# Attention products with the probabilities as stationary operand, in a loop by single steps

## Chip, cores and metric

One Trainium2 chip, the same program on its 8 cores. Each core computes 256 of the 2048 rows of the output. The metric is the device time in microseconds of the slowest core. One execution was profiled; its span goes from the first to the last instruction of the core that is shown.

## The reference

All in float32, for x of shape 1 x 2048 x 128:

```python
x = x + 0.5 * ffn(layernorm(x), w_gate, w_up, w_down)
x = x + attention(layernorm(x))
x = x + 0.5 * ffn(layernorm(x), w_gate, w_up, w_down)

# attention: 16 heads of 64
q = z @ wq @ fcq_w + fcq_b; k = z @ wk @ fck_w + fck_b; v = z @ wv @ fcv_w + fcv_b
attn = softmax(einsum('bihd,bjhd->bhij', q, k) / 8)
return einsum('bhij,bjhd->bihd', attn, v).reshape(b, n, 1024) @ fco_w + fco_b
# ffn: (silu(x @ wg.T) * (x @ wu.T)) @ wd.T, weights int32 / 127, hidden 384
```

## The kernel before, in words

**Fold.** The head matrices are folded, so that all 16 heads share one set of keys (`KK`, `K1`) and one set of 64-wide values (`TT`), and each head has its own queries (`QQ`, with what rounding to float16 leaves in `QL`) and its own output matrix (`GG`). Values are kept in two float16 parts, high and low, side by side in `TT`.

**Blocks, steps, units.** A block is 512 columns of queries: 256 rows of a core times 2 heads. There are 8 blocks. A block takes 8 steps, so there are 64 steps; a step t handles two tiles of 128 keys. For each step TensorE (PE) computes the scores transposed (keys on the partitions, 512 queries in the free dimension): four matmuls of 512 columns, L1333 and L1334, into one of two pairs of PSUM banks `S`. ScalarE (ACT) reads these twice through the exponential, once rounded to float16 (`Ph`, L763), once in float32 (`Pf` in `work`, L773). GpSimd (POOL) subtracts the two and writes the low part `Pl` in float16 (`remainder`, L569). `Pf` has two buffers, so ACT's L773 of step t waits for POOL's L569 of step t - 2. `Ph` and `Pl` are rings of 6 (`RING`).

**Products.** The probabilities are the moving operand, 512 columns each. `products_hi` (L1380) multiplies both parts of the values (128 stationary columns) with `Ph` into bank `UB`, 2 matmuls a step. `products_lo_and_sums` does 8 matmuls a step that each fill 32 columns of the array: the high values with `Pl` (L1404, twice for each key tile), and a matrix of ones with `Ph` and with `Pl` (L1407) into bank `SUMB`, for the denominators. Four of them lie beside each other in the array.

**Maxima.** The exponentials need a bound on each query's scores. It is found ahead, in untransposed score tiles (L1139, or in pairs of halves, L1147), 16 units for each block, each reduced by VectorE (DVE) with L887. They go through two PSUM banks (`job_banks`); PE waits on `job_free` before it fills a bank again. When the 16 units of a block are done, DVE folds them, POOL splits the shift into two float16 parts (`split_shifts`, L638 to L640), and SyncE moves these with 4 DMAs (L490) into two rows of `QL`. `scores(8g)` waits for them. From step 52 on no unit is left, and DVE takes half of each remainder from POOL (`SHARED`, L1041); from step 54 on it also rounds `Ph` in each even step (`ROUNDED_LATE`, L1038).

**Order.** Every engine runs a list written out by hand. The loop goes by double cycles of 4 steps. PE's list in one: scores(t), scores(t+1), two `products_hi` of the steps t-2 and t-1, scores(t+2), `products_hi`, scores(t+3), `products_hi`, then `products_lo_and_sums` of four steps in a row, with units of maxima in the named slots between them (`UNIT_SLOTS`), and at a block's end `out`.

**Block's end.** ACT copies `UB` (L784), DVE copies `SUMB` (L1047), SyncE moves the sums with 4 DMAs (`moved_sums`, L500), PE multiplies with `GG` (`out`, four float32 matmuls, L1362), and DVE adds the sums and inverts them (L1024, L1025) and adds the four products to X, each scaled (L999). After the last block the sums go through a transpose on PE (L1354) and L990 and L992.

**Before and after the loop** come the first FFN, the projections and `G` (the fold into `GG`), and then the last norm and FFN (`AFTER`), which the change leaves as they are but for `G`.

## Time and profile before

| what | us |
|---|---|
| median of 3 runs | 234.93 (234.3 to 235.86) |
| span of the profiled execution, slowest core | 231.7 |
| spans of the 8 cores | 230.7 to 231.7 |
| busy: PE, DVE, ACT, POOL | 215.7, 157.3, 180.8, 169.2 |
| the loop's part, from the first exponential to the last product (64.7 to 217.9 on the span) | 153.2 |

Engines: PE is TensorE's matmuls, PEld its weight loads, SP is SyncE. In the tables below "busy" is the union of the instructions' times on one engine. Matmuls are pipelined: one of 512 columns is shown as 0.38 us long, but the next starts 0.22 us after it, so the pace is the distance of the starts. In a row of the timeline "x24" means 24 instructions merged, and the time is that from the first start to the last end. A float32 matmul has two records, a float16 matmul one.

### The profile page before, as it was taken

How to read it: one execution, taken by the hardware profiler on the slowest of the kernel's cores; microseconds unless marked ns; L12 is line 12 of the kernel's file. 1: busy time of each engine (PE TensorE's matmuls, PEld its weight loads, DVE VectorE, ACT ScalarE, POOL GpSimd, SP SyncE). 2: the span in 40 equal slices, each digit the busy share in tenths (PEclk: the TensorE clock that was granted, in tenths of full speed). 3: DMA queues.
4: the chain of work that ended last, by engine and by line, in shares of the span. 5: the costliest groups of instructions: out<-in, count | busy, mean ns of one | idle time of the engine just before them, and what ended most of it. 6: DMA issues, size and time to landing. Idle time of an engine off the chain costs nothing.

```text
span 231.7 us, 4400 instructions; the slowest of 8 cores (230.7 to 231.7 us)
## 1 busy us (share of the span) xinstructions
PE 215.7 (93%) x1544; PEld 112.2 (48%) x1544; DVE 157.3 (68%) x364; ACT 180.8 (78%) x247; POOL 169.2 (73%) x157
## 2 busy tenths in 40 slices
PE   7789899999899989999999999999999999999774
PEld 7757467657533333443453453353345334434463
DVE  2389985999876837676864955856685456767552
ACT  3189869888889788789969969978996997888301
POOL 6436485271969987999889898898988987875210
DMA  5880000122100000000000000000000000000000
GB/s 138 218 178 4 0 3 3 34 57 59 24 14 0 0 3 1 0 0 4 1 0 3 1 0 3 0 5 2 0 2 3 0 1 0 3 2 3 0 0 23
DMA packets 15239, 4.59 MB, mean 20 GB/s; under 512 B 9241, under 2 KB 15026, under 8 KB 15218
## 3 DMA queue, kind: packets, MB, share of 16 engines
q1 hardware_dynamic: 14274, 3.73, 8.4%
q10 hardware_dynamic: 944, 0.59, 0.9%
q8 instruction: 12, 0.20, 0.4%
q14 instruction: 9, 0.07, 0.1%
HBM read 3.09 MB, written 0.13 MB: 14 GB/s over the span
## 4 chain that ended last, share of the span: by engine, by line
PE 50%; POOL 14%; DVE 11%; ACT 8%; issue 8%; DMA 5%; SPq 2%; POOLq 0%; DVEq 0%; ACTq 0%
POOL Pl L569 13%; PE banks L1404 8%; PE banks L1333 5%; DVE pm L887 5%; PE banks L1334 5%; PE banks L1380 4%; PE banks L1139 4%; PE banks L1132 4%; ACT work L773 4%; PE banks L1212 4%; DMA X<-in_z 3%; PE banks L1111 3%; PE banks L1362 2%; ACT Ph L763 2%; PE banks L1147 2%
## 5 line engine op out<-in xcount | busy, mean ns | idle before, releaser
L569 POOL TENSOR_TENSOR Pl<-work,Ph 128x1024 f16<-128x1024 f32 (+1 forms) x63 | 126.0, 2024 | 18.0 <-ACT work L773 13.6
L887 DVE TENSOR_REDUCE pm<-banks 128x1 f32<-128x512 f32 x128 | 83.1, 686 | 32.5 <-PE banks L1147 20.9
L763 ACT ACTIVATE Ph<-banks,scales 128x1024 f16<-128x1024 f32 x59 | 66.6, 1130 | 15.7 <-PE banks L1334 15.7
L773 ACT ACTIVATE work<-banks,scales 128x1024 f32<-128x1024 f32 x63 | 71.3, 1132 | 4.6 <-POOL Pl L569 2.9
L1333 PE MATMUL banks<-QQ,KK 128*128 128x512 f16 x128 | 48.7, 381 | 4.3 <-DMA QL<-shift_parts 1.6
L1334 PE MATMUL banks<-QL,K 66*128 66x512 f16 x128 | 48.6, 380 | 0.0
L1380 PE MATMUL banks<-Ph,TT 128*128 128x512 f16 x128 | 37.2, 378 | 0.3 <-DVE Ph L1038 0.3
L1139 PE MATMUL banks<-KK,QQ 128*128 128x512 f16 x90 | 32.9, 380 | 1.2 <-DVE pm L887 0.5
L1404 PE MATMUL banks<-Pl,TT 128*32 128x512 f16 x256 | 31.0, 381 | 0.6 <-POOL Pl L569 0.6
L1407 PE MATMUL banks<-Ph,ones 128*32 128x512 f16 x128 | 30.9, 381 | 0.0
L1407 PE MATMUL banks<-Pl,ones 128*32 128x512 f16 x128 | 30.9, 381 | 0.0
L1333 PEld LDWEIGHTS banks<-QQ,KK 128*128 128x128 f16 x128 | 12.6, 98 | 24.4 <-ACT work L773 7.1
L1380 PEld LDWEIGHTS banks<-Ph,TT 128*128 128x128 f16 x128 | 12.4, 97 | 15.0 <-ACT work L770 0.7
L1404 PEld LDWEIGHTS banks<-Pl,TT 128*32 128x32 f16 x256 | 11.2, 96 | 15.9 <-issue 4.4
L1334 PEld LDWEIGHTS banks<-QL,K 66*128 66x128 f16 x128 | 12.5, 98 | 11.3
L1139 PEld LDWEIGHTS banks<-KK,QQ 128*128 128x128 f16 x90 | 8.9, 100 | 16.6 <-DVE pm L887 8.3
L999 DVE SCALAR_TENSOR_TENSOR X<-banks,rsum,X 128x128 f32<-128x128 f32 x32 | 9.8, 346 | 10.5 <-PE banks L1362 10.2
L1414 PE MATMUL banks<-ident 128*128 128x128 f32 x90 | 13.6, 308 | 1.5 <-POOL ident L518 1.5
L1414 PEld LDWEIGHTS banks<-ident 128*128 128x128 f32 x90 | 12.6, 221 | 2.0 <-POOL ident L518 1.5
L817 DVE BATCH_NORM_STATS2 stats<-X 128x6 f32<-128x128 f32 x34 | 7.4, 279 | 7.2 <-DMA X<-in_z 7.2
L1041 DVE TENSOR_TENSOR Pl<-work,Ph 128x512 f16<-128x512 f32 x11 | 8.7, 794 | 5.0 <-ACT work L773 4.8
L1407 PEld LDWEIGHTS banks<-Ph,ones 128*32 128x32 f16 x128 | 10.8, 96 | 0.0
(169 smaller groups left out, 305.9 us busy)
## 6 DMA issues: line engine op xcount, KB each, us to landing
X<-in_z SPq DMA_DIRECT2D x4, 256.0 KB, 7.7
fo_u<-in_fco_w SPq DMA_DIRECT2D x1, 512.0 KB
QQ<-QQ SPq DMA_DIRECT2D x16, 32.0 KB, 1.9
QL<-shift_parts SPq DMA_DIRECT2D x28, 0.5 KB, 2.1
moved_sums<-fo_u SPq DMA_DIRECT2D x28, 1.0 KB, 2.0
fq<-in_fcq_w SPq DMA_DIRECT2D x1, 256.0 KB, 3.9
fk<-in_fck_w SPq DMA_DIRECT2D x1, 256.0 KB, 4.6
fv<-in_fcv_w SPq DMA_DIRECT2D x1, 256.0 KB, 5.2
```

The source lines that it names most:

```text
L569: nc.gpsimd.tensor_tensor(Pl[:, t % RING, part], Pf[:, t % 2, part], Ph[:, t % RING, part], ALU.subtract).then_inc(lo_ready, 1)
L763: nc.scalar.activation(Ph[:, t % RING, :].rearrange("p (k q) -> p k q", k=KPS), scores, ACT.Exp, scale=scales[:, 2:3])
L773: nc.scalar.activation(Pf[:, t % 2, :].rearrange("p (k q) -> p k q", k=KPS), scores, ACT.Exp, scale=scales[:, 2:3]).then_inc(exp_done, 1)
L887: return nc.vector.reduce_max(pm[:, block_ % 2, tile, chunk:chunk + 1], full, AXX)
L999: last = nc.vector.scalar_tensor_tensor(X[:, u, :], full[:, P * q:P * (q + 1)], rsum[:, q:q + 1], X[:, u, :], ALU.mult, ALU.add)
L1139: return nc.tensor.matmul(full, every(QQ, QB * block_ + first_of(tile)), KK[:, tokens(chunk)], start=True, stop=True)
L1333: nc.tensor.matmul(S[t % 2][:, k, :], KK[:, keys], QQ[:, tokens(g)], start=True, stop=False)
L1334: last = nc.tensor.matmul(S[t % 2][:, k, :], K1[0:SCORE_ROWS, keys], QL[0:SCORE_ROWS, tokens(g)], start=False, stop=True)
L1380: nc.tensor.matmul(UB, TT[:, KPS * js + k, :, :].rearrange("p a d -> p (a d)"), Ph[:, s % RING, QB * k:QB * (k + 1)], start=js == 0 and k ...
L1404: nc.tensor.matmul(UB[rows, :], TT[:, KPS * js + k, 0, rows], lo, start=False, stop=final, skip_group_check=True)
L1407: last = nc.tensor.matmul(SUMB[32 * n:32 * (n + 1), :], ones16[:, :], part, start=first, stop=final)
L1414: nc.tensor.matmul(bank[:, 0:P], ident[:, :], ident[:, :], start=True, stop=True)
```

## The change

- **Products.** Each tile of 128 queries x 128 keys of the probabilities is now the stationary operand, and the values are the moving one. For each of the 8 tiles of a step there are three matmuls: `Ph` with high values and a column of ones (65 columns), `Ph` with low values (64), `Pl` with high values and ones (65). They are summed in one bank, `UB`, as four groups of 65 columns, queries on the partitions; column 64 of each group is the denominator. That is 24 matmuls of 64 or 65 columns a step in the place of 2 + 8 of 512. `SUMB` isn't needed; its bank becomes a third one for maxima and output.
- **Loop by steps.** The double cycles and slots go. In step t PE does one half of scores(t), a unit, the other half, one half of the products of step t - 4 (`LAG`), a unit, the other half. The first four steps of the loop have three units. Units are all done by step 50, so `SHARED` begins at step 51.
- **Block's end.** DVE inverts the denominators, which stand in `UB`, and scales (`normalise_products`); PE transposes the result (`turn`, two float32 transposes), DVE copies it, PE multiplies with `GG`, now two matmuls of 128 rows for the pair of heads (`out`), and DVE adds to X in one instruction. ACT's copy, the 28 DMAs of sums and the transpose of sums go. The first products of the next block wait for `u_normalised`.
- **Fold.** `G` has 2 fills of a bank instead of 4; `fvT` is zeroed and filled by halves; `K_below` with its 4 DMAs goes.

`split_shifts` on POOL, the exponentials and the remainders stay as they are.

```diff
-CYCLES = STEPS // 2
-CPB = SPB // 2
 RING = 6
+LAG = 4
+SUM_COLUMN = 2 * DK
+VALUE_STRIDE = 2 * DK + 2
 SPLIT = (1,2)
 H_RING = 4
...
-
-    first, end = (AHEAD + UNITS_PER_CYCLE * c + min((c + 1) // 2, CATCH_UP) for c in (cycle - 1, cycle))
-    return [divmod(n, UNITS) for n in range(first, end) if n < BLOCKS * UNITS]
+def units_before(step):
+
+    steps = step - EARLY
+    return min(AHEAD + UNITS_PER_STEP * steps + min(steps, CATCH_UP), BLOCKS * UNITS)
+
+
+def units_of(step):
+
+    return [divmod(n, UNITS) for n in range(units_before(step), units_before(step + 1))]
 
 
...
-def jobs_of(cycle):
-
-    return maxima_behind(cycle, *UNIT_SLOTS) + products_due(cycle)
-
-
-JOBS = [job for cycle in DOUBLE_CYCLES for job in jobs_of(cycle)] + [("out", BLOCKS - 1), ("sums", BLOCKS - 1)]
+def block_before(step):
+
+    g, j = divmod(step - LAG - 1, SPB)
+    return g if j == SPB - 1 and g >= 0 else None
+
+
+def turned_at(step):
+
+    return block_before(step)
+
+
+def out_at(step):
+
+    return block_before(step - 1)
+
+
+def jobs_of(step):
+
+    jobs = [("max", unit) for unit in units_of(step)]
+    if turned_at(step) is not None:
+        jobs.append(("turn", turned_at(step)))
+    if out_at(step) is not None:
+        jobs.append(("out", out_at(step)))
+    return jobs
+
...
-        U, sums = fo_u[:, 0:QB], fo_u[DK:P, QB:2 * QB]
+        U = fo_u[:, 0:OWN].rearrange("p (s a d) -> p s a d", s=2, a=2)
+        UT = fo_u[:, OWN:2 * OWN]
...
         S = [banks[:, 0:2, :], banks[:, 2:4, :]]
         UB, SUMB = banks[:, 6, :], banks[:, 7, :]
-        job_banks = [banks[:, 4, :], banks[:, 5, :]]
+        products = UB.rearrange("p (q c) -> p q c", q=TPB)
+        job_banks = [banks[:, 4, :], banks[:, 5, :], banks[:, 7, :]]
...
-            fill(nc.gpsimd.memset(ones16[:, :], 1.0), 6)
+            fill(nc.gpsimd.memset(TT[:, :, SUM_COLUMN:SUM_COLUMN + 1], 1.0), 6)
             fill(nc.gpsimd.memset(fkT[:, :, :], 0.0), 7)
             fill(nc.gpsimd.memset(tallest[:, :], 0.0), 8)
+            fill(nc.gpsimd.memset(fvT[:, :, :, :], 0.0), 9)
...
 
-            def copy_products(g):
-
-                act.wait_ge(product_done, SPB * (g + 1))
-                if g == BLOCKS - 1:
-                    for a in range(2):
-                        own = slice(OWN * a, OWN * (a + 1))
-                        nc.scalar.copy(U[:, own], UB[:, own]).then_inc(u_copied, 1)
-                    return
-                nc.scalar.copy(U, UB).then_inc(u_copied, 1)
...
+            for t in range(EARLY, STEPS):
+                probabilities(t)
...
+                full = job_banks[JOB_INDEX[kind, n] % len(job_banks)]
+                dve.wait_ge(job_full, JOB_INDEX[kind, n] + 1)
                 if kind == "max":
-                    dve.wait_ge(job_full, JOB_INDEX[kind, n] + 1)
                     last = maximum(*n, full)
+                elif kind == "turn":
+                    last = nc.vector.tensor_copy(UT, full[:, 0:OWN])
                 elif kind == "out":
-
-                    dve.wait_ge(sums_moved, SUM_MOVES * (n + 1))
-                    link(nc.vector.reduce_sum(qsum[:, :], moved_sums[:, :, :].rearrange("p r t -> p t r"), AXX))
-                    link(nc.vector.reciprocal(rsum[:, :], qsum[:, :]))
                     if n == 0:
                         dve.wait_ge(x_biased, OWN_TILES)
-                    dve.wait_ge(job_full, JOB_INDEX[kind, n] + 1)
-                    last = add_products(full)
+                    last = nc.vector.tensor_tensor(X[:, 0:OWN_TILES, :], full[:, 0:OWN].rearrange(
+                        "p (u e) -> p u e", u=OWN_TILES), X[:, 0:OWN_TILES, :], ALU.add)
                 last.then_inc(job_free, 1)
 
...
+            def normalise_products(g):
 
                 dve.wait_ge(product_done, SPB * (g + 1))
-                nc.vector.tensor_copy(sums, SUMB[DK:P, :]).then_inc(sums_copied, 1)
+                if g >= 1:
+
+                    dve.wait_ge(job_free, JOB_INDEX["turn", g - 1] + 1)
+                nc.vector.reciprocal(rsum[:, :], products[:, :, DK]).then_inc(sums_inverted, 1)
+                dve.wait_ge(sums_inverted, g + 1)
+                nc.vector.tensor_tensor(U.rearrange("p s a d -> p a s d"), products[:, :, 0:DK].rearrange(
+                    "p (a s) d -> p a s d", a=2), rsum[:, :].rearrange("p (a s) -> p a s", a=2).unsqueeze(3).to_broadcast(
+                        [P, 2, 2, DK]), ALU.mult).then_inc(u_normalised, 1)
 
             for what, i in VECTOR_BEFORE:
                 around(what, i)
+
             def unit_job(unit):
...
+            for t in range(EARLY, STEPS):
+                if turned_at(t) is not None:
+                    normalise_products(turned_at(t))
+                if t - 2 in SHARED:
+                    lo_share(t - 2)
+                for unit in units_of(t):
                     unit_job(unit)
-                for _, unit in maxima_behind(cycle, *UNIT_SLOTS[1:6]):
...
                     wait_emptied(pe, "fvT", 0)
                     pe.wait_ge(fc_in["fo"], 16 * 2)
-                    other = give(what, i + 1)
-                    for k in range(4):
-                        for a, to in enumerate((full, other)):
-                            h = 8 * (i // 2) + 2 * k + a
-                            done = last if k or a else None
-                            last = nc.tensor.matmul(to[:, P * k:P * (k + 1)],
-                                                    fvT[half(a), h // 2, :, :].rearrange("p a d -> p (a d)"),
-                                                    fo[half(a), h // 2, :], start=True, stop=True)
-                    done.then_inc(gen_full[bank_and_use(what, i)[0]], 1)
-                    last.then_inc(gen_full[bank_and_use(what, i + 1)[0]], 1)
-                    return
+                    for k in range(TPB):
+                        pair = TPB * i + k
+                        last = nc.tensor.matmul(full[:, P * k:P * (k + 1)],
+                                                fvT[:, pair, :, :].rearrange("p a d -> p (a d)"), fo[:, pair, :],
+                                                start=True, stop=True)
                 last.then_inc(gen_full[bank_and_use(what, i)[0]], 1)
 
-            def scores(t):
+            def scores_may_begin(t):
                 g, j = divmod(t, SPB)
                 if t == 0:
...
+            def score_half(t, k):
+                g, j = divmod(t, SPB)
+                tile = KPS * j + k
+                keys = slice(P * tile, P * (tile + 1))
+                nc.tensor.matmul(S[t % 2][:, k, :], KK[:, keys], QQ[:, tokens(g)], start=True, stop=False)
+                last = nc.tensor.matmul(S[t % 2][:, k, :], K1[0:SCORE_ROWS, keys],
+                                        QL[0:SCORE_ROWS, tokens(g)], start=False, stop=True)
+                if k == KPS - 1:
+                    last.then_inc(scores_ready, 1)
...
+            def products_may_begin(s):
+                g, js = divmod(s, SPB)
                 if s == 0:
                     pe.wait_ge(gen_free[2], last_uses(TENSOR_BEFORE)[2])
                     for b in range(NTB):
                         wait_emptied(pe, "V", b)
+                    pe.wait_ge(const_ready, 6)
+                if js == 0 and g >= 1:
+
+                    pe.wait_ge(u_normalised, g)
                 pe.wait_ge(exp_done, s + 1)
                 if s in ROUNDED_LATE:
                     pe.wait_ge(rounded, ROUNDED_LATE.index(s) + 1)
-                if js == 0 and s >= SPB:
...
+            def products_of(s, k):
+
+                js = s % SPB
+                if s == STEPS - 1:
+                    pe.wait_ge(lo_share_ready, len(SHARED) + k)
+                first, final = js == 0 and k == 0, js == SPB - 1 and k == KPS - 1
+                tile = KPS * js + k
+                for q in range(TPB):
+                    at = QB * k + P * q
+                    high, low = Ph[:, s % RING, at:at + P], Pl[:, s % RING, at:at + P]
+                    high_values, low_values = TT[:, tile, DK:SUM_COLUMN + 1], TT[:, tile, 0:DK]
+                    nc.tensor.matmul(products[:, q, 0:DK + 1], high, high_values, start=first and q == 0, stop=False,
+                                     skip_group_check=True)
+                    nc.tensor.matmul(products[:, q, 0:DK], high, low_values, start=False, stop=False,
+                                     skip_group_check=True)
+                    last = nc.tensor.matmul(products[:, q, 0:DK + 1], low, high_values, start=False, stop=final,
+                                            skip_group_check=True)
+                if k == KPS - 1:
+                    last.then_inc(product_done, 1)
 
...
+            for t in range(EARLY, STEPS):
+                s, units = t - LAG, units_of(t)
+                scores_may_begin(t)
+                score_half(t, 0)
+                for unit in units[:1]:
+                    job("max", unit)
+                score_half(t, 1)
+                for unit in units[1:-1]:
+                    job("max", unit)
+                if s >= 0:
+                    products_may_begin(s)
+                    products_of(s, 0)
+                for unit in units[1:][-1:]:
+                    job("max", unit)
+                if s >= 0:
+                    products_of(s, 1)
+                if turned_at(t) is not None:
+                    job("turn", turned_at(t))
+                if out_at(t) is not None:
+                    job("out", out_at(t))
+            for s in range(STEPS - LAG, STEPS):
+                if s == STEPS - 1:
+                    keep_warm(gate_banks[0], WARM_WAIT)
+                products_may_begin(s)
+                for k in range(KPS):
+                    products_of(s, k)
+            job("turn", BLOCKS - 1)
+            job("out", BLOCKS - 1)
             keep_warm(SUMB, WARM_END)
             pe.wait_ge(job_free, len(JOBS))
```

What moves on PE in the steady part of the loop. Before, in one double cycle, from the first product matmuls on (L1139 and L1147 are units; the last three rows come eight times):

```order
L1380 MATMUL banks<-Ph,TT 128x512 x2
L1139 MATMUL banks<-KK,QQ 128x512
L1333 MATMUL banks<-QQ,KK 128x512
L1334 MATMUL banks<-QL,K1 128x512
L1333 MATMUL banks<-QQ,KK 128x512
L1334 MATMUL banks<-QL,K1 128x512
L1380 MATMUL banks<-Ph,TT 128x512 x2
L1147 MATMUL banks<-KK,QQ 128x512
L1147 MATMUL banks<-K_below,QQ 128x512
L1404 MATMUL banks<-Pl,TT 32x512 x2
L1407 MATMUL banks<-Ph,ones16 32x512
L1407 MATMUL banks<-Pl,ones16 32x512
```

After, one step up to the first of its eight tiles (L1234 and L1235 are the scores, L1053 a unit; the last three rows come eight times, with another unit behind the fourth):

```order
L1234 MATMUL banks<-QQ,KK 128x512
L1235 MATMUL banks<-QL,K1 128x512
L1053 MATMUL banks<-KK,QQ 128x512
L1234 MATMUL banks<-QQ,KK 128x512
L1235 MATMUL banks<-QL,K1 128x512
L1299 MATMUL banks<-TT,Ph 128x65
L1301 MATMUL banks<-TT,Ph 128x64
L1303 MATMUL banks<-TT,Pl 128x65
```

The remainders and sums, which were collected behind four steps, follow each step's scores now, and no matmul uses a part of the array.

What moves on DVE behind a block's end. Before (L887 is a unit, L1047 the copy of the next block's sums):

```order
L1024 TENSOR_REDUCE qsum<-moved_sums 128x4
L1025 RECIPROCAL rsum<-qsum 128x4
L999 SCALAR_TENSOR_TENSOR X<-banks,rsum,X 128x128 x4
L887 TENSOR_REDUCE pm<-banks 128x1 x9
L1047 COPY fo_u<-banks 64x512
L887 TENSOR_REDUCE pm<-banks 128x1 x3
L859 TENSOR_REDUCE tops<-pm 128x4
```

After (L835 is a unit, L978 and L980 are `normalise_products`, L952 the copy of the turned result, L956 the sum into X):

```order
L978 RECIPROCAL rsum<-banks 128x4
L980 TENSOR_TENSOR fo_u<-banks,rsum 128x2x2x64
L835 TENSOR_REDUCE pm<-banks 128x1 x2
L952 COPY fo_u<-banks 128x256
L835 TENSOR_REDUCE pm<-banks 128x1 x2
L956 TENSOR_TENSOR X<-banks,X 128x256
L835 TENSOR_REDUCE pm<-banks 128x1 x11
```

The reduction and inversion of moved denominators and four scaled sums became two instructions ahead of a step's units, one behind them, and one a step later.

## Rows read from the trace of the kernel before

**Rows 1.** Cores: span and mean granted clock of the slowest core.

```profile
core 1: 231.7 us, clock 1.000
```

**Rows 2.** Windows: start, phase before block 1, middle, tail, end, and one block.

```profile
core 1: us, PE busy (x) PEld busy (x) DVE busy (x) ACT busy (x) POOL busy (x), PEclk, DMA share, GB/s
64.70:85.39 20.69, 18.71 (x111) 7.31 (x113) 14.00 (x24) 18.53 (x19) 18.14 (x14) 1.00 0.03 4
85.39:189.89 104.50, 102.24 (x739) 43.12 (x738) 70.31 (x142) 90.89 (x93) 94.41 (x60) 1.00 0.03 2
189.89:217.86 27.97, 26.80 (x220) 11.62 (x219) 18.19 (x32) 20.15 (x22) 19.70 (x16) 1.00 0.03 2
...
137.89:157.17 19.28, 18.92 (x137) 8.03 (x136) 12.79 (x27) 16.80 (x18) 17.36 (x12) 1.00 0.04 3
```

**Rows 3.** Timeline of ACT at the start of a block's middle.

```profile
157.17 1.12 ACT L763 ACTIVATE Ph<-banks,scales 128x1024 f16<-128x1024 f32 x1 [1.95 <-PE banks L1334]
```

**Rows 4.** Timeline of POOL: remainders in a block's middle and in the tail.

```profile
140.09 8.39 POOL L569 TENSOR_TENSOR Pl<-work,Ph 128x1024 f16<-128x1024 f32 x4 [1.06 <-ACT work L773]
149.26 4.21 POOL L569 TENSOR_TENSOR Pl<-work,Ph 128x1024 f16<-128x1024 f32 x2 [0.78 <-ACT work L773]
...
193.07 2.27 POOL L569 TENSOR_TENSOR Pl<-work,Ph 128x512 f16<-128x512 f32 x2
197.14 3.19 POOL L569 TENSOR_TENSOR Pl<-work,Ph 128x512 f16<-128x512 f32 x2 [1.79 <-ACT work L773]
201.00 3.19 POOL L569 TENSOR_TENSOR Pl<-work,Ph 128x512 f16<-128x512 f32 x2 [0.68 <-PE banks L1407]
```

**Rows 5.** Chain of waits, 512-column matmuls; timeline of PE, use of array parts.

```profile
30.63 1.73 PE banks L1132 x8
...
104.95 0.39 PE L1147 MATMUL banks<-KK,QQ 64*128 64x512 f16 x1
...
105.27 0.39 PE L1404 MATMUL banks<-Pl,TT 128*32 128x512 f16 x2
```

**Rows 6.** Timeline of PE: runs of short matmuls (stationary, moving, type).

```profile
34.60 1.50 PE L1212 MATMUL banks<-w_down,work 128*128 128x128 f16 x24
...
39.19 2.84 PE L1212 MATMUL banks<-w_down_t,work 128*128 128x128 f32 x24
...
51.64 1.10 PE L1257 MATMUL banks<-wv_scaled,X1T 128*128 128x64 f32 x8
```

**Rows 7.** Groups of weight loads by form: busy us, mean ns of one.

```profile
L1380 PEld LDWEIGHTS banks<-Ph,TT 128*128 128x128 f16 x128 | 12.4, 97 | 15.0 <-ACT work L770 0.7
...
L1257 PEld LDWEIGHTS banks<-wv_scaled,X1T 128*128 128x128 f32 x32 | 4.0, 192 | 1.3 <-issue 1.2
...
L1240 PEld LDWEIGHTS banks<-fkT,fqT 128*65 128x65 f32 x16 | 1.9, 138 | 0.3
```

**Rows 8.** Windows: the densest stretch of PE instructions.

```profile
199.79:201.34 1.55, 1.55 (x33) 0.76 (x32) 1.32 (x2) 1.55 (x3) 0.87 (x2) 1.00 0.00 0
```

**Rows 9.** Timeline of the last block's end, and two small operations behind it.

```profile
217.86 0.65 ACT L782 COPY fo_u<-banks 128x256 f32<-128x256 f32 x2 [4.04 <-PE banks L1407]
...
218.38 1.18 PE L1362 MATMUL banks<-GG,fo_u 128*128 128x128 f32 x8 [0.57 <-ACT fo_u L782]
...
220.41 0.18 DVE L992 RECIPROCAL rsum<-qsum 128x4 f32<-128x4 f32 x1
220.63 1.25 DVE L999 SCALAR_TENSOR_TENSOR X<-banks,rsum,X 128x128 f32<-128x128 f32 x4
...
224.59 0.41 PE L1111 MATMUL banks<-ident,XN 128*128 128x128 f32 x2 [1.32 <-DVE XN L826]
...
225.52 0.43 DVE L883 TENSOR_TENSOR XTL<-banks,XT 128x256 f16<-128x256 f32 x1 [1.07 <-ACT XT L697]
```

**Rows 10.** Timeline of POOL near the start of the program.

```profile
3.98 0.96 POOL L524 MEMSET fkT<- 128x1040 f32 x1
```

285 lines of the change are left out of this document (48 added, 237 removed), and 2 rows, old and new, of the table SCALAR_BEFORE.

## The prediction

> **What bounds the kernel now.** I read the cores first, to see whether one die is throttled: the slowest core has a span of 231.7 us at a granted clock of 1.000, the level of 2.4 GHz [rows 1]. The median of the runs shown is 234.93, so 3.2 us lie around the span; I make the sum against the span and add them.
>
> Second, the windows. The stretch from POOL's step 8 to its step 51 takes 104.50 us, in which no engine is busy all the time but PE: 102.24, against POOL 94.41, ACT 90.89, DVE 70.31 [rows 2]. One block in it repeats every 19.27 us, with PE 18.9, POOL 17.36, ACT 16.80 and DVE 12.8 busy [rows 2]. Busy PE is no measure of full PE, so I count its work by the pace of starts: eight matmuls of 512 columns take 1.73 us in the chain of waits, 0.216 each [rows 5]. A block has 32 score matmuls, 16 for the high products and 16 groups of four beside each other, which is 64 x 0.216 = 13.8 us; its 16 units are up to 3.5 more, and four float32 matmuls with GG 0.9. That is 18.2 at most, and at each change between the full array and parts of it 0.1 is lost: L1147 to L1404 is 0.32 where 0.22 is due [rows 5]. So PE is nearly full, and its order is coarse: remainders and sums of four steps stand in a row in front of the next scores, and there ACT idles 1.95 us until scores come [rows 3], and POOL 1.06 and 0.78 until ACT has the next exponential [rows 4]. Nobody is the bound by work alone; PE by its work plus its order sets the 19.27.
>
> Third, POOL's timeline, for the floor under that: four remainders take 8.39 us with the last one 2.13 long, so they follow each other at 2.09 [rows 4]. ACT needs about 16.15 a block without its copy (16.80 less the 0.65 that a copy of this size takes at 217.86 [rows 9]). If PE gets out of the way, POOL is next: 17.36 a block, and 94.41 over the whole stretch.
>
> **The change, part by part.**
>
> *Products.* What goes from PE per step are 2 + 2 places of 0.216 = 0.86 us. What comes are 24 matmuls of 64 or 65 columns, each with a weight load of its own. Call the pace of such a pair X. No row shows it, so I bound it. From above: 24 pairs of 128 x 128 in float16 take 1.50 us, of which the last one is 0.22 long, so (1.50 - 0.22) / 23 = 56 ns [rows 6]. From below: the pace goes with the columns, 216 ns for 512 and 56 for 128, a line of 0.417 ns a column plus 2.3, which gives 29.5 for 65. Which end holds depends on whether the load hides. Float32 speaks against the change: 24 pairs with 128 moving columns follow at (2.84 - 0.28) / 23 = 111 ns, and with 64 moving columns at (1.10 - 0.28) / 7 = 118 [rows 6]. Half the columns bought nothing there, so the load set the pace. But those loads are shown 192 ns long, one of 65 float32 columns 138, and the float16 load 97 [rows 7]. From 138 to 192 are 63 columns, 0.86 ns each; so 82 of every load is latency, 110 the float32 load's own work, and only about 15 the float16 load's. 15 is less than 29.5, so I take X = 30 and keep 56 as the other end. Feeding the instructions is a second risk: the densest stretch has 65 in 1.55 us, 24 ns each [rows 8]; a step after has about 60 in 2.1 us, 35 each on average, but 48 of them in 0.72 us, which must have been queued ahead.
>
> With X = 30 a block costs PE 48 x 0.216 = 10.4 for scores and units, 192 x 0.030 = 5.8, 0.7 for `turn` and `out` (two transposes, and four records where eight take 1.18 now [rows 9]), and no more changes to parts of the array: 16.9. The wait that is added, `u_normalised`, has the first products of a block behind it, and behind these all of PE's step. DVE needs 0.2 + 0.43 for it (reciprocal, and 256 columns from a bank [rows 9]), while PE does five matmuls, 1.08, so it is hidden unless DVE is still in the unit before; I take 0.2. PE: 17.1, below POOL's 17.36. Order no longer holds back scores either: they stand first in each step.
>
> *The stretch to step 51.* Floor 94.41 [rows 2]. PE at 17.1 and POOL at 17.36 are so close that in-order waits will cost something; I take 0.35 a block, 1.9 in all: 96.3 in the place of 104.50, **-8.2**. The stretch before, 64.70 to 85.39, is left as it is: POOL is busy 18.14 of its 20.69 already [rows 2], and step 8 waits for the shifts behind POOL's split, which doesn't move.
>
> *Step 51.* Half of its remainder goes to DVE: 2.09 becomes 1.13, as 2.27 for two halves shows [rows 4]; **-1.0**. DVE, busy 70 of 104 us in the stretch [rows 2], has the room.
>
> *Tail.* Pairs of steps follow POOL and ACT at about 4.0 us (193.07, 197.14, 201.00 [rows 4]): exponential, rounding on DVE, remainder, with Pf free again only then. PE's work falls from 2 x 1.73 to 2 x 1.58 and isn't in that circle. DVE's waits for `turn` and `out` stand at other places; **0**, give or take 1.5.
>
> *The last block's end.* Before, from the copy at 217.86 to the last sum, 220.63 + 1.25 = 221.88: 4.0 us [rows 9]. After: reciprocal 0.2, scaling 0.43, two transposes 0.41 (L1111 in [rows 9]), copy 0.43, four records of matmul 0.65 (about half of the eight), addition 0.43, and 0.3 for the handing on: 2.85. With one matmul of 512 columns less ahead of it: **-1.2**.
>
> *Cost nothing:* the added zeroing on POOL at the start (like the one of 0.96 us [rows 10]; the first norms wait for the loads of X), one more small copy for `fvT` on ACT, two `G` less (ACT had slack there, DVE sets the first scores), 32 DMAs less on SyncE. What hides the first two is the wait for loads and for DVE's maxima; without it they would cost 1 us. If SyncE's shorter list brings the first shifts earlier, up to 1 us is gained.
>
> Sum: 231.7 - 8.2 - 1.0 - 1.2 = 221.3; with 3.2 around it **224.5**.
>
> [...]
>
> **The rivals.**
>
> *A pair between the ends (X about 40), or PE's waits eat the gain.* Then a block is 10.4 + 192 x 0.040 + 0.7 + 0.2 = 19.0, 0.3 less than now, and 5.4 blocks give -1.6; with the -1.0 and -1.2 that is 227.9 + 3.2 = 231.1. For it: no row has such short pairs, and the queue must feed 48 instructions at 15 ns. Against: the load's own 15 ns fits beside the 30.
>
> *The pair keeps its price (slower).* If fewer than 128 columns don't make a pair cheaper than 56 ns, since load or issue sets the pace, as it does for float32 [rows 6], a block on PE is 10.4 + 10.7 + 0.9 = 22.0, 2.7 more than now; over 5.4 blocks +14.6. In the tail two steps then cost 2 x (0.86 + 1.34) = 4.4 where 4.0 is the pace: +2.4. 231.7 + 14.6 + 2.4 - 1.0 - 0.5 = 247.2, + 3.2 = 250.4. It decides from X = 42 on, where a block equals 19.27.
>
> *The change works on PE, but DVE or POOL take it back*: POOL slower beside DVE's new operations, which read and write the same memory. For it: half remainders beside DVE take 3.19 for two in the tail, where the first two took 2.27 [rows 4]. Against: DVE adds only three operations of 0.43 to a block. It would give 226 to 229, within the forecast's own side.
>
> **How the numbers follow.** Forecast, with all that keeps a block between 17.4 and 18.4 (the third rival's 0.05 is in it): 0.60, and its own range is 221.5 to 229. The small gain, 229 to 235: 0.16. The pair that keeps its price, 236 to 254: 0.20. Something better than the floor I read, below 221: 0.04. A difference of 1% is about what a measurement of this kernel can tell from no change. Faster by over 1% (below 232.6): 0.72; within: 0.08; slower: 0.20. The range must reach into the slower case until no more than 2 in 10 is left out: X = 48 gives a block of 20.5, +6.7, and with the rest about 239. So 220.5 to 240.
>
> **What would show each step.** The starts of the matmuls of 65 columns: 28 to 32 ns apart if the load hides; 45 or 56 if not, and then everything else is wrong. The period of a block: 17.4 to 18.0, POOL's remainders without idle time, ACT waiting for POOL and not for scores. PE's waits on DVE at a block's start under 0.5. The end from the last product to X complete 2.85. The forecast is wrong if PE still is what ACT waits for, or if POOL's remainders have become longer than 2.13.

## The result and the profile after

The change takes 225.3 us in the median (224.97 to 225.73, 4 runs) where the kernel before took 234.62 beside it; the ratio is 0.961, with a 95% interval of 0.957 to 0.965. The forecast was 224.5. The profiled execution took 224.97, its slowest core 222.9. In four of the experiments below one execution had cores of a die at a lower granted clock and was 6 to 12% longer; the ratios leave it out, the medians don't.

The cores first. Before, they lay within 1.0 us of each other and near full clock; now they are 3 us apart, and the three slowest (cores 3, 4 and 6, 222.1 to 222.9 us) are the three with the lowest granted clock, 0.985.

```profile
core 1: 219.9 us, clock 0.992
...
core 5: 220.0 us, clock 1.000
core 6: 222.9 us, clock 0.985
core 7: 220.5 us, clock 1.000
```

The windows of core 6, the slowest: POOL's step 0 to 8, 8 to 51, 51 to the last products, and the end. They are cut where [rows 2] are, but for the first, which begins there at the first exponential, 2.3 us ahead of POOL's step 0. The last row is one block of the second stretch. The columns are the same as there (length, then PE, PEld, DVE, ACT and POOL busy, granted clock, DMA share, GB/s).

```profile
66.52:87.30 20.78, 16.99 (x169) 9.02 (x169) 13.96 (x25) 16.33 (x16) 17.33 (x11) 0.87 0.02 2
87.30:183.64 96.34, 95.59 (x1351) 61.55 (x1350) 67.57 (x126) 91.38 (x87) 94.09 (x60) 0.99 0.02 2
183.64:210.11 26.47, 22.89 (x417) 17.12 (x415) 17.71 (x24) 20.58 (x22) 19.53 (x16) 1.00 0.02 3
210.11:222.90 12.79, 8.17 (x65) 7.01 (x64) 4.82 (x15) 1.47 (x4) 0.96 (x2) 1.00 0.04 10
...
116.88:134.27 17.39, 17.38 (x248) 11.26 (x247) 12.60 (x24) 16.87 (x17) 17.31 (x13) 1.00 0.03 2
```

A block is 17.39 us where it was 19.27 [rows 2], and POOL is busy for 17.31 of it: the floor that the prediction read, with nothing on top. But the first row was not foreseen. It is 2.4 us longer than before, where the same distance was 85.39 - 67.00 = 18.4, and its clock is 0.87.

PE's timeline shows the pairs. The triples of four tiles, half a step's products, come in 0.36 us:

```profile
76.58 0.19 PE L1299 MATMUL banks<-TT,Ph 128*128 128x65 f16 x1
76.61 0.19 PE L1301 MATMUL banks<-TT,Ph 128*128 128x64 f16 x1
76.64 0.19 PE L1303 MATMUL banks<-TT,Pl 128*128 128x65 f16 x1
76.67 0.19 PE L1299 MATMUL banks<-TT,Ph 128*128 128x65 f16 x1
...
76.94 0.38 PE L1053 MATMUL banks<-KK,QQ 128*128 128x512 f16 x1
...
82.75 0.61 PE L1234 MATMUL banks<-QQ,KK 128*128 128x512 f16 x1 [3.04 <-DMA QL<-shift_parts]
```

From 76.58 to 76.94 are twelve pairs, 30 ns each. The reader should look at the starts: a record is shown 0.19 long, but the next starts 0.03 behind it. The last row is what went wrong elsewhere. PE stands idle for 3.04 us in front of the first scores of block 1, until the DMAs bring the shifts, and its next matmuls take 0.61 to 0.63 instead of 0.38, because the clock has fallen to 0.50, the lower level of 1.2 GHz. The windows of core 6 show that:

```profile
81.00:83.00 2.00, 0.24 (x1) 0.13 (x2) 0.00 (x0) 0.00 (x0) 2.00 (x2) 0.71 0.01 0
83.00:85.00 2.00, 2.00 (x8) 0.74 (x7) 0.69 (x1) 0.00 (x0) 0.93 (x1) 0.50 0.00 0
85.00:87.00 2.00, 2.00 (x27) 1.47 (x26) 0.69 (x1) 1.90 (x2) 0.00 (x0) 0.50 0.00 0
87.00:89.00 2.00, 2.00 (x15) 0.90 (x14) 0.69 (x1) 0.32 (x2) 1.70 (x1) 0.58 0.00 0
```

POOL's timeline on core 6 shows what it costs there:

```profile
87.30 2.13 POOL L531 TENSOR_TENSOR Pl<-work,Ph 128x1024 f16<-128x1024 f32 x1 [3.37 <-ACT work L736]
91.10 4.22 POOL L531 TENSOR_TENSOR Pl<-work,Ph 128x1024 f16<-128x1024 f32 x2 [1.67 <-ACT work L736]
...
99.52 16.75 POOL L531 TENSOR_TENSOR Pl<-work,Ph 128x1024 f16<-128x1024 f32 x8
```

From step 12 (99.52) on POOL has no idle time. Up to there core 6 needs 33.0 us from its step 0, core 5, whose clock stayed at 1.00 although PE waited 2.7 us there too, 29.9; before, all eight needed 30.1.

The end of the last block, in order of time:

```profile
209.92 0.19 PE L1303 MATMUL banks<-TT,Pl 128*128 128x65 f16 x1
210.15 0.18 DVE L978 RECIPROCAL rsum<-banks 128x4 f32<-128x4 f32 x1 [1.51 <-PE banks L1303]
210.37 0.42 DVE L980 TENSOR_TENSOR fo_u<-banks,rsum 128x256 f32<-128x256 f32 x1
210.94 0.41 PE L1025 MATMUL banks<-ident,fo_u 128*128 128x128 f32 x2 [0.82 <-DVE fo_u L980]
211.38 0.42 DVE L952 COPY fo_u<-banks 128x256 f32<-128x256 f32 x1 [0.59 <-PE banks L1025]
211.96 0.71 PE L1266 MATMUL banks<-GG,fo_u 128*128 128x128 f32 x4 [0.61 <-DVE fo_u L952]
...
212.70 0.42 DVE L956 TENSOR_TENSOR X<-banks,X 128x256 f32<-128x256 f32 x1 [0.89 <-PE banks L1266]
```

From the reciprocal to the last sum are 213.12 - 210.15 = 2.97 us, where 4.02 stood [rows 9].

The span as a sum, core 6 against core 1 before: start of step 0 -0.5, step 0 to 8 +2.4, step 8 to 51 -8.2, from there to the last product -1.5, the end -1.0: -8.8.

### The profile page after: what moved, and what is told of

It reads as the page before. It is cut to its first block, busy times and chain, and to the rows that moved or that the text cites. A ratio compares the mean times of both kernels' runs of the same rounds, so it can differ in the third digit from the quotient of the medians.

```text
span 222.9 us, 6085 instructions; the slowest of 8 cores (219.9 to 222.9 us)
## 1 busy us (share of the span) xinstructions
PE 204.7 (92%) x2404; PEld 138.5 (62%) x2404; DVE 155.2 (70%) x341; ACT 178.7 (80%) x237; POOL 169.9 (76%) x158
## 4 chain that ended last, share of the span: by engine, by line
PE 33%; POOL 32%; issue 18%; DVE 6%; DMA 5%; ACT 3%; SPq 2%; POOLq 0%; DVEq 0%; ACTq 0%
POOL Pl L531 30%; PE banks L1046 4%; PE banks L1117 4%; PE banks L1053 3%; DMA X<-in_z 3%; PE banks L1025 3%; PE banks L1234 3%; PE banks L1235 3%; DMA QL<-shift_parts 2%; PE banks L1150 2%; PE banks L1162 2%; PE banks L1299 2%; PE banks L1303 2%; SPq L461 2%; PE banks L1301 1%
## 5 line engine op out<-in xcount | busy, mean ns | idle before, releaser
L835 DVE TENSOR_REDUCE pm<-banks 128x1 f32<-128x512 f32 x128 | 85.6, 688 | 33.9 <-PE banks L1053 33.6
L1299 PE MATMUL banks<-TT,Ph 128*128 128x65 f16 x512 | 58.3, 193 | 1.5 <-POOL Pl L531 1.5
L1303 PE MATMUL banks<-TT,Pl 128*128 128x65 f16 x512 | 58.2, 195 | 0.0
L1301 PE MATMUL banks<-TT,Ph 128*128 128x64 f16 x512 | 58.0, 192 | 0.0
L1234 PE MATMUL banks<-QQ,KK 128*128 128x512 f16 x128 | 49.5, 386 | 6.9 <-DMA QL<-shift_parts 5.0
L1299 PEld LDWEIGHTS banks<-TT,Ph 128*128 128x128 f16 x512 | 48.3, 99 | 11.3 <-DVE fo_u L980 2.9
L1301 PEld LDWEIGHTS banks<-TT,Ph 128*128 128x128 f16 x512 | 47.6, 97 | 12.3 <-issue 0.8
L1235 PE MATMUL banks<-QL,K 66*128 66x512 f16 x128 | 49.6, 387 | 0.0
L1053 PE MATMUL banks<-KK,QQ 128*128 128x512 f16 x128 | 47.8, 386 | 0.9 <-DVE pm L835 0.7
L1303 PEld LDWEIGHTS banks<-TT,Pl 128*128 128x128 f16 x512 | 47.4, 97 | 0.0
L1234 PEld LDWEIGHTS banks<-QQ,KK 128*128 128x128 f16 x128 | 12.7, 99 | 16.7 <-DMA QL<-shift_parts 5.9
L1053 PEld LDWEIGHTS banks<-KK,QQ 128*128 128x128 f16 x128 | 12.7, 101 | 12.4 <-DVE pm L835 3.8
L1235 PEld LDWEIGHTS banks<-QL,K 66*128 66x128 f16 x128 | 12.5, 98 | 8.6 <-issue 0.6
L1311 PEld LDWEIGHTS banks<-ident 128*128 128x128 f32 x90 | 13.2, 230 | 1.5 <-POOL ident L479 1.5
L969 DVE TENSOR_TENSOR Pl<-work,Ph 128x512 f16<-128x512 f32 x12 | 10.6, 884 | 2.6 <-ACT work L736 2.4
L659 ACT CAST XT<-banks 128x512 f16<-128x512 f32 (+1 forms) x5 | 2.7, 546 | 10.1 <-PE banks L1025 10.1
```

What stands on the lines that cost most here:

```text
L835: return nc.vector.reduce_max(pm[:, block_ % 2, tile, chunk:chunk + 1], full, AXX)
L969: nc.vector.tensor_tensor(Pl[:, t % RING, part], Pf[:, t % 2, part], Ph[:, t % RING, part], ALU.subtract).then_inc(lo_share_ready, 1)
L1053: return nc.tensor.matmul(full, every(QQ, QB * block_ + first_of(tile)), KK[:, tokens(chunk)], start=True, stop=True)
L1234: nc.tensor.matmul(S[t % 2][:, k, :], KK[:, keys], QQ[:, tokens(g)], start=True, stop=False)
L1235: last = nc.tensor.matmul(S[t % 2][:, k, :], K1[0:SCORE_ROWS, keys], QL[0:SCORE_ROWS, tokens(g)], start=False, stop=True)
L1299: nc.tensor.matmul(products[:, q, 0:DK + 1], high, high_values, start=first and q == 0, stop=False, skip_group_check=True)
```

## The experiments

In all that follows POOL's remainders are the yardstick: "from step 12 to 51" is the distance of the starts of these remainders on one core. Times of a group were taken beside the kernel before, so ratios are compared.

### Products and order apart

The change does two things to PE, new products and a new order. Two kernels take one each; the new block end and the new fold go with the new products. The first has the new order and the old products:

```diff
-            for cycle in DOUBLE_CYCLES[:-1]:
...
+            for t in range(EARLY, STEPS):
+                s, units = t - LAG, units_of(t)
+                scores_may_begin(t)
+                score_half(t, 0)
...
+                if s >= 0:
+                    products_hi(s)
+                for unit in units[1:][-1:]:
+                    job("max", unit)
+                if s >= 0:
+                    products_lo_and_sums(s)
```

> The products of before (512 moving columns, sums in a bank of their own, moved sums) in the new order, step by step. Theory (the gain came from PE's work on the products, not from the order): a block on PE stays 18.2 us of work and gets more changes between the full array and parts of it, 0.1 to 0.2 a step, so 19.0 to 19.8 against 19.27; with the shared remainder of step 51 the time is 233 to 238 us. Rival (the coarse order was what held the blocks back): a block falls to about 18.3, 5.4 blocks give -5, time 227 to 230 us.

Measured: 245.73 us, ratio 1.049 (1.047 to 1.051). Both expectations were too low, and the sign of the rival is refuted: with the old products the new order costs 11 us. Of these 6.2 lie between step 8 and 51 and 3.4 in steps 51 to 62; the latter were not taken apart. A block is 20.75 instead of 19.27, and PE's timeline shows why (one step; L1274, L1275 scores, L1078 a unit, L1327 high products, L1351 and L1354 low products and sums on quarters of the array):

```profile
132.19 0.39 PE L1274 MATMUL banks<-QQ,KK 128*128 128x512 f16 x1
...
133.72 0.38 PE L1078 MATMUL banks<-KK,QQ 128*128 128x512 f16 x1
134.03 0.39 PE L1351 MATMUL banks<-Pl,TT 128*32 128x512 f16 x2
...
134.25 0.38 PE L1351 MATMUL banks<-Pl,TT 128*32 128x512 f16 x2
...
134.57 0.39 PE L1274 MATMUL banks<-QQ,KK 128*128 128x512 f16 x1
```

A step takes 134.57 - 132.19 = 2.38 us: ten places of 0.217, and 0.1 at each of two changes, 133.72 to 134.03 and 134.25 to 134.57 being 0.31 and 0.32. The old order has these changes once in four steps. That is what grouping four steps was good for. It says nothing against ACT's idle time that it caused [rows 3], but that was the smaller evil.

Does a part of the 11 us come from units, which the old order runs in pairs on halves of the array and the new one singly? The kernel before, with its units one by one:

```diff
-                if len(found) < 2:
-                    for due in found:
-                        job(*due)
-                else:
-                    for rows, due in enumerate(found):
-                        job(*due, rows=rows)
+                for due in found:
+                    job(*due)
```

> The kernel before, with the units that it runs two beside each other in the upper and lower half of the array run one after the other (as both the new order and the change do). Theory (of the 11.4 us that the new order cost with the old products, only the smaller part is the lost halves; the rest is a change between the full array and quarters in every step instead of every fourth): 17 pairs in the stretch to step 51, each 0.217 more, less 0.1 for a change that goes: +2 to +3.7, time 236 to 238.5 us. Rival (the lost halves explain it nearly all): 243 us or more.

Measured: 235.44 us, ratio 1.006 (1.004 to 1.009). A block goes from 19.27 to 19.49. The halves are worth 1.5 us of the 11, less than the 2 to 3.7 expected, and the rival falls. What is left, 1.26 us a block, is about what twelve more changes of 0.1 come to (16 a block in the new order, 4 in the old).

The second kernel has the new products in the old order:

```diff
+                for n in (2, 3):
+                    scores(t + n)
+                    for due in half[n][0]:
+                        job(*due)
+                    products_hi(s + n)
+                    for due in half[n][1]:
+                        job(*due)
+                for n in range(4):
+                    products_lo(s + n)
```

> The new products in the old order: scores of two steps, high products, and the low products of four steps in a row. Theory: PE's block is 16.9 us of work whatever the order, the row of low products lasts 32 x 0.030 = 0.96 us where 1.73 stood, so POOL still sets the block at 17.4 to 17.8 and the time is 225 to 228 us. Rival (the order is needed too): ACT still waits more than 1 us for scores every four steps, a block is 18.5 or more, and the time 231 us or above.

Measured: 223.56 us, ratio 0.955 (0.953 to 0.956), a little below the theory's range and better than the change itself (0.957 to 0.965). From step 12 to 51 it takes 84.2 to 84.6 us on its eight cores, the change 84.1: in the steady state the order of the new products is nearly free. From step 51 to 62 it is slower, 23.5 against 22.3 us, and from step 62 to the end faster, 16.4 against 17.1. It wins ahead of step 12, where it needs 29.2 to 30.1 us from step 0 and the change 29.8 to 33.0: PE comes later to the first scores of block 1, waits 1.4 to 1.9 us for the shifts there instead of 1.9 to 3.0, and POOL does not stall behind them.

| ratio to before | old order | new order |
|---|---|---|
| old products | 1 | 1.049 |
| new products | 0.955 | 0.961 |

So the whole gain belongs to the products. The last row doesn't say that the new order is worse by itself: from step 12 to the end the old one takes 0.6 to 1.0 us more (124.0 to 124.4 us against 123.4), and it wins by the wait for the shifts, which the runs below take up. No run has the old order without that wait.

### What a pair costs

Every product matmul is issued twice in a row; numerator and sums both double.

```diff
+                    for twice in range(2):
+                        nc.tensor.matmul(products[:, q, 0:DK + 1], high, high_values,
+                                         start=first and q == 0 and twice == 0, stop=False, skip_group_check=True)
...
```

> Every product matmul issued twice in a row, 48 pairs a step (product and sum both double, the quotient is the same). Theory (a pair costs 30 ns of PE and PE's work is next behind POOL): a block is 10.4 + 384 x 0.030 + 0.7 + 0.2 = 22.8 us, 5.4 more than now over 5.4 blocks, and some 3 to 4 in the tail: 257 to 261 us. Rival 1 (PE has room that the busy share hides): under 245. Rival 2 (48 pairs in a row run the queue dry, and the pace falls to 40 ns or worse): a block of 26 or more, time above 272 us.

Measured: 258.48 us in the one execution, as the theory had it; both rivals fall. The starts are 30.2 ns apart in the mean over 2964 pairs, and a block is what the sum by PE's work gave, 22.8; POOL now idles 0.6 to 1.2 us in front of nearly every remainder.

```profile
122.54:145.40 22.86, 22.86 (x439) 17.08 (x438) 12.80 (x23) 16.96 (x16) 17.61 (x11) 1.00 0.03 3
```

Next, each product matmul is cut in two, at 32 columns, with a load for each half.

```diff
+                    for c in (slice(0, DK // 2), slice(DK // 2, DK + 1)):
+                        nc.tensor.matmul(products[:, q, c], high, high_values[:, c],
+                                         start=first and q == 0 and c.start == 0, stop=False, skip_group_check=True)
...
```

> Every product matmul cut into two of 32 or 33 columns, with a weight load each: 48 pairs a step of half the width. Theory (the pace goes with the moving columns while the load's own 15 ns is less): 0.417 x 32.5 + 2.3 = 16 ns a pair, a block of 17.5, time 225 to 228 us. Rival (load or issue has a floor of about 28 ns, and 65 columns sat on it): 257 to 261 us as with double pairs. In between, the starts tell the floor: each ns above 16 adds 0.38 us to a block.

Measured: 245.2 us in the one execution, neither end. The timeline (a row is two pairs):

```profile
145.91 0.20 PE L1300 MATMUL banks<-TT,Ph 128*128 128x32 f16 x2
145.96 0.20 PE L1303 MATMUL banks<-TT,Ph 128*128 128x32 f16 x2
...
146.51 0.38 PE L1053 MATMUL banks<-KK,QQ 128*128 128x512 f16 x1
```

24 pairs in 0.60 us are 25 ns each, and 2762 of 2964 distances are 25 exactly. So there is a floor, at 25 ns, for pairs of a float16 load of 128 columns and a short matmul. At 65 columns a pair lies just above it, at the 29.5 that the line through 128 and 512 columns gives; narrower pieces would have bought little. With the mean distance, 25.1 ns, the block is 10.4 + 384 x 0.0251 + 0.9 = 20.9, and 20.87 was measured. The prediction's 15 ns for the load's own work was too low as a bound of the pace; it did no harm, since 25 is below 30 too. Whether the floor is the load or the issue of two instructions, these runs don't tell.

### The wait for the shifts

Theory: PE has less work of its own, so it reaches the first scores of block 1 earlier, and there waits for a chain that the change left where it was (POOL's split, SyncE's DMAs); where that idle time is long the clock falls. The split is moved one remainder up, from the front of step 5 to the front of step 4 (the DMAs then go out 2.1 us earlier):

```diff
-                if g < BLOCKS and t == SPB * g - (SHIFTS_AHEAD if g > 1 else SHIFTS_AHEAD - 1):
+                if g < BLOCKS and t == SPB * g - SHIFTS_AHEAD:
```

> The change, with POOL's split of block 1's shifts one step earlier (before remainder 4 instead of remainder 5). Theory (the stretch to step 8 got longer since PE, with less work of its own, stands idle until the DMAs of the shifts land, and its clock falls on the cores where that is longest): the shifts land 2.1 us earlier, PE idles about 0.9 us ahead of scores(8) instead of 3.0, no core's clock falls, POOL is at step 12 27.9 us after step 0 on all cores (after: 29.8 to 33.0); time 220.5 to 222 us. Rival (ACT or DVE sets the pace there, and the DMA wait is only shown because it ends last): under 0.7 us gained, 224.6 or more.

Measured: 220.16 us, ratio 0.940 (0.936 to 0.944). The rival falls. On core 6, step 0 to 8 and 8 to 51:

```profile
66.06:83.44 17.38, 16.62 (x199) 9.29 (x199) 15.09 (x27) 17.18 (x17) 17.30 (x12) 1.00 0.03 2
83.44:178.01 94.57, 93.13 (x1322) 60.17 (x1321) 66.41 (x125) 90.55 (x87) 94.00 (x62) 1.00 0.02 2
```

17.38 stand where the change had 20.78 and the kernel before 18.4, and PE no longer waits for the shifts at all, where 0.9 us was expected. The stretch to step 51 is then within 0.2 of the floor of 94.41 [rows 2]. Two cores of this execution still lost 1.1 to 1.4 us ahead of step 4, at a clock of 0.992 in the mean; that is another place.

The chain behind the shifts did not end where it had ended before. In the change SyncE issues the first of its four DMAs 11.2 us after step 0, as before (core 3, late by 1 us already, 12.2), but on five of the eight cores the last of the four lands up to 1.1 us later. For this last DMA on core 6, and behind the dots on core 0, the profile's DMA view has:

```profile
q8 instruction: 1, 0.02, 2.8%
QL<-shift_parts SPq DMA_DIRECT2D x1, 0.5 KB, 3.1
...
QL<-shift_parts SPq DMA_DIRECT2D x1, 0.5 KB, 2.0
```

The first row is one transfer of 0.02 MB on the queue of the instructions. On cores 2, 4, 5, 6 and 7 it begins while the four DMAs are under way, and the last of these takes 2.7 to 3.2 us to land; on cores 0, 1 and 3 it begins over 1 us behind the last landing, and 2.0 us stand there, and 2.0 to 2.1 on all cores before. With the earlier split it comes behind them on all eight cores. In the runs with the small matmuls and with DVE's share, both below, late landing and overlap go together on every core too. No run moved this transfer alone, so that it is the cause is not shown.

The same edit in the kernel before is the control:

> The kernel before, with the same earlier split of block 1's shifts that took 5 us off the change. Theory (before, PE arrives at scores(8) with a backlog and waits only 1.4 us for the shifts, at full clock): those 1.4 and what POOL waits behind them are all there is to gain, 0.7 to 2 us, time 232.3 to 233.8 us. Rival (the wait cost before as much as after, so the change did not bring it): 229.5 to 230.5 us.

Measured: 232.98 us, ratio 0.995 (0.992 to 0.998). Worth 1.1 us, as the theory had it. So the wait was there before at 1.4 us on every core, and the change made it dear. Its length grew by two parts: PE comes 0.5 us earlier (13.1 to 13.2 us after step 0 instead of 13.7, but for core 3), and on five cores the shifts land up to 1.1 us later.

One step later instead:

```diff
+                if g < BLOCKS and t == SPB * g - (SHIFTS_AHEAD if g > 1 else SHIFTS_AHEAD - 2):
```

> The change, with the split of block 1's shifts one step later. Theory (the wait for the shifts is the path, and its length lets the clock fall): the shifts land 2.1 us later, PE idles about 5 us, the granted clock falls behind it on all eight cores, POOL is at step 12 33 to 35 us after step 0 everywhere; time 226.5 to 228.5 us, and the spans of the cores closer together. Rival (the clock's fall has nothing to do with the idle time): one to five cores at 0.985 as in the change, all later by 2.1.

Measured: 226.82 us, ratio 0.969 (0.966 to 0.973). PE waits 4.1 to 4.8 us, and the clock falls behind it on all eight cores, also on core 5:

```profile
79.00:81.00 2.00, 0.03 (x1) 0.00 (x0) 0.39 (x1) 1.24 (x2) 2.00 (x2) 1.00 0.05 0
81.00:83.00 2.00, 0.00 (x0) 0.00 (x0) 0.00 (x0) 0.00 (x0) 2.00 (x2) 1.00 0.10 1
83.00:85.00 2.00, 1.89 (x17) 1.15 (x18) 0.69 (x1) 0.41 (x1) 0.29 (x1) 0.76 0.03 8
85.00:87.00 2.00, 2.00 (x20) 1.17 (x18) 0.69 (x1) 1.72 (x2) 0.21 (x1) 0.50 0.00 0
```

From step 0 to 12 the cores need 32.8 to 34.7 us, as expected; that their spans would lie closer together was not so (222.1 to 225.0). So the fall follows the idle time: nowhere at this place with up to 1.9 us (the new products in the old order), on six of eight cores with 1.9 to 3.0 (the change), on all with 4.1 and more. In between, the length alone does not decide: cores 0 and 1 fell after 2.0 us and core 5 did not after 2.7, nor did a core of the run with DVE's share, below, after 3.0.

Is it the clock or the wait that costs? 70 small matmuls keep PE busy while the shifts travel; they write columns of the product bank that nobody reads.

```diff
+                if t == SPB:
+                    for _ in range(WARM_SHIFTS):
+                        nc.tensor.matmul(products[:, 0, DK + 2:P], KK[:, 0:P], KK[:, 0:P - DK - 2], start=False,
+                                         stop=False, skip_group_check=True)
```

> The change, with 70 matmuls of 62 columns into unused columns of the product bank ahead of scores(8), about 2.1 us, so that PE isn't idle while the shifts travel. Theory (on most cores the idle time of 3 us lets the clock fall, which costs 1.5 to 3 us behind it): granted clock 1.00 on all cores, POOL at step 12 29.8 to 30.2 us after step 0 on all, time 222.3 to 223.5 us. Rival 1 (the clock's fall costs nothing, since the DMA wait hides it): same as the change, 225.3. Rival 2 (the clock falls all the same, for the work just ahead of it): same clock table as the change.

Measured: 224.92 us, ratio 0.958 (0.954 to 0.963), not told apart from the change. Half of the theory held: no core loses time between steps 8 and 9 any more, and step 12 comes 29.8 to 30.4 us after step 0 on all. With the earlier split it came after 27.9 and on core 6 of the change after 33.0; so of these 5.1 us about 2 to 2.5 are the wait at full clock, and the rest is the clock. But in this execution three cores lost the clock elsewhere, two of them in the tail, where PE also has idle time (core 7):

```profile
180.00:185.00 5.00, 4.94 (x69) 3.37 (x67) 3.92 (x5) 4.44 (x6) 4.92 (x7) 1.00 0.03 3
185.00:190.00 5.00, 3.04 (x43) 2.03 (x42) 2.85 (x4) 3.29 (x4) 4.29 (x3) 0.82 0.05 0
190.00:195.00 5.00, 5.00 (x73) 3.28 (x71) 2.08 (x3) 3.43 (x4) 2.25 (x2) 0.83 0.00 0
```

Steps 51 to 62 took 24.6 us there instead of 22.3, and the program ends with its slowest core. Why the change's own cores kept the clock in the tail is open.

### Who sets a block

Theory: POOL at 17.36, PE at 17.1 next. From step 8 on DVE takes 128 of the 1024 columns of each remainder.

```diff
+SHARE_FROM, SHARE = 8, 128
+SHARED = [t for t in range(STEPS) if t >= SHARE_FROM]
...
+def own_columns(t):
+
+    return QB if t >= TAIL_STEP else KPS * QB - SHARE if t in SHARED else KPS * QB
...
-                part = slice(0, QB if t in SHARED else KPS * QB)
+                part = slice(0, own_columns(t))
```

> The change, with the last 128 of 1024 columns of each remainder from step 8 on given to DVE. Theory (POOL's 17.36 us is the floor of a block, PE's 17.1 next behind it): a remainder takes 1.83, the block falls to PE's 17.0 to 17.15, POOL gets idle time, PE none; -1.3 to -2 us, time 223.3 to 224.1. Rival 1 (PE is the bound already, and POOL only as busy): block 17.35 or more, time 225. Rival 2 (DVE beside POOL slows it or delays the units): block above 17.5, time above 226.

Measured: 224.33 us, ratio 0.957 (0.953 to 0.961), a gain over the change that the intervals don't resolve, and the block says that the theory fell. The windows, one block of core 6:

```profile
128.50:146.03 17.53, 17.21 (x253) 11.18 (x249) 16.18 (x32) 16.42 (x17) 15.79 (x13) 1.00 0.02 2
```

DVE's group for its share, over two blocks (busy us, mean ns of one):

```profile
L975 DVE TENSOR_TENSOR Pl<-work,Ph 128x128 f16<-128x128 f32 x16 | 10.1, 632 | 0.0
```

POOL has its 1.7 us of idle time, yet the block is 17.53 and not 17.1. PE has 17.21 of busy time, and waits 0.3 at the block's start for `normalise_products`, since DVE, at 16.18 busy, is late. 128 columns cost DVE 632 ns beside POOL. Inside a block a step now takes 2.03 us where POOL's 2.09 stood, and that is PE's work: 6 x 0.216 + 24 x 0.030 = 2.02. At the block's start this is lost again (two steps of 2.14 and 2.58), which is what the second rival said of the block, though not of the time. So PE was right behind POOL, nearer than the prediction's 17.1, and it looks as if freeing POOL needs an engine with more room than DVE; none was tried.

### Two more, on top of the earlier split

In the last step the high products go ahead of the wait for the last remainder:

```diff
+                if s == STEPS - 1:
+                    for part in ("high", "low"):
+                        for k in range(KPS):
+                            products_of(s, k, (part,))
```

> The change, with the earlier split as in the first of these runs, and in the last step the high products (two thirds of its pairs) ahead of the wait for the last remainder. Theory: as the earlier split alone, and the time from POOL's step 62 to the end falls by 16 pairs of 30 ns, 17.05 to 16.55; time 220 to 221.5 us. Rival: the wait for the last remainder lets PE idle and hides them, so 17.05 stays.

Measured: 221.27 us, ratio 0.944 (0.940 to 0.947). From step 62 to the end are 17.04 to 17.29 us on the eight cores, where 17.05 stood: the rival was right, the pairs were never on the path.

And the low part of block 7's queries, two POOL operations ahead of remainder 11, goes ahead of remainder 0, where POOL waits for ACT anyway:

```diff
                 if what == "scores":
+                    if i == 0:
+                        left_of_queries(*LATE_QUERIES)
                     remainder(i)
...
-                if t == LATE_STEP:
-                    left_of_queries(*LATE_QUERIES)
```

> The change with the earlier split, and the low part of the last block's queries (two POOL operations, 1.5 us with their gap, that stand ahead of remainder 11) moved ahead of remainder 0, where POOL waits 1.6 us for ACT. Theory (POOL is the path from step 0 to step 51, PE follows it with a slack of a few tenths a block): POOL is at step 51 1.2 to 1.5 us earlier counted from step 0 (110.4 to 110.8 instead of 112.0), time 218.7 to 219.2 us. Rival (PE is level with POOL and sets the steps as soon as POOL gives way): POOL shows idle time behind step 11 and under 0.5 us is gained, 219.7 or more.

Measured: 220.21 us, ratio 0.939 (0.936 to 0.942): the rival's time, but not its mechanism. The theory's worked: step 51 comes 110.5 us after step 0 on the undisturbed cores where 111.9 to 112.0 stood, so POOL was the path and PE could follow, and four cores need 215.5 to 216.8 us. The time hardly moved, because in this execution the clock of three others fell ahead of step 4 and cost them 1.3 us. Windows of core 0, and behind the dots of core 5:

```profile
64.00:66.00 2.00, 1.97 (x10) 0.71 (x9) 2.00 (x4) 2.00 (x3) 1.71 (x4) 1.00 0.06 13
66.00:68.00 2.00, 1.27 (x6) 0.21 (x3) 2.00 (x5) 1.91 (x3) 2.00 (x2) 1.00 0.04 8
...
64.00:66.00 2.00, 2.00 (x8) 0.74 (x6) 0.82 (x2) 1.25 (x2) 1.84 (x3) 0.64 0.15 33
66.00:68.00 2.00, 2.00 (x6) 0.66 (x5) 1.07 (x2) 1.13 (x2) 1.78 (x3) 0.50 0.00 0
```

PE had waited 1.0 us for DVE's last write of `QL` just ahead on both cores; only one lost its clock. Its ratio, 6% below the kernel before, is the lowest that was run, and not told apart from that of the earlier split alone.

## Why the prediction came out as it did

**The total** was 0.8 off, less than its parts. The span came out at 222.9 for 221.3. Against the sum, step 0 to 8 cost 2.4 that it did not have; the start, 0.5, and the stretch behind step 51, 0.5, gave more than it had. The 3.2 added around the span, a median of the runs less the span of one of them, was 2.4 here, so half of the miss was hidden by luck.

**The pair at 30 ns** was right: twelve in 0.36 us, and 30.2 in the mean with double pairs. That the load hides held, and the rivals that kept 40 or 56 ns fell with it; the margin was smaller than the 15 ns that the prediction read for the load, since the pace has a floor of 25. By the Trainium skill, "TensorE: Matmul & The Clock Gate", section "Back-to-back issue gap", a stream of load and matmul keeps some 81 ns a pair at 128 columns; the trace before has 56 at 128 [rows 6], the change 30 at 65 and the cut pairs 25 at 32. The measurement decides: here the spacing is shorter, and falls with the columns down to a floor.

**The stretch from step 8 to 51** came out at 96.34, for 96.3 predicted, but by two errors that cancel, which is luck. The term "in-order waits will cost something; I take 0.35 a block, 1.9 in all" was mis-sized: it measured 0.2 in all, the block being 17.37 to 17.39 on POOL's floor. In its place stand 1.7 us between steps 8 and 9 (3.80 where 2.09 is due), which the prediction did not have; core 5, whose clock held, has 94.6.

**The step that failed** is "the stretch before, 64.70 to 85.39, is left as it is". It argued from POOL's busy time and from the split, "which doesn't move". POOL's split did not move, but PE did, and had 1.9 to 3.0 us of idle time in front of the shifts instead of 1.4. From step 0 to 8 that cost 2.4 us on the slowest core, and 1.7 behind it. PE's earlier arrival costs hardly anything by itself, as the shifts' landing sets step 8; what costs is the clock, which fell to 0.50 behind the idle time, and on five cores the landing. On core 6 the shifts land 1.1 us later than before (16.2 us after step 0 for 15.1), and POOL's step 8 comes 4.55 us behind them, where it was 3.28 before and 3.49 on core 5, whose clock held. The earlier split shows what the wait is worth: 5 us in the change, 1.1 in the kernel before.

**"Nobody is the bound by work alone; PE by its work plus its order"** gave the order too much. With new products the old order has most blocks at 17.4 and some up to 17.9, and with old products the new order is much the worse. ACT's idle 1.95 us [rows 3] was a sign of PE's work, not of how coarse the order was: with the new products in the old order ACT waits at most 0.7 at a time for scores from step 12 to 49. That PE's part changes cost 0.1 each was read rightly [rows 5] and is what the old products hung on.

**Step 51 and the tail**: -1.0 and 0 predicted, -1.5 measured to the last product. Half of step 51 took 1.61 and not 1.13, so that term gave only -0.5; the rest is the tail's, inside the 1.5 given. Steps 51 to 62 take 22.3, with old order 23.5, before 24.2, so here the new order does help, by 1.2; behind step 62 it gives back 0.7 of that.

**The last block's end**: 2.97 for 2.85 predicted.

**The small items at nothing** held, as far as the spread of the cores lets one see: step 0 starts at 65.9 to 67.3 us on the eight cores, before at 65.9 to 67.0.
